# The last edge batch moved into the expert block, with the first half's routing between its steps

**Trace summary.** How to read it: one execution, slowest core, us unless ns; L and a number is a source line. 1 busy time by engine, 2 the same in 40 slices (tenths; PEclk the granted TensorE clock), 3 DMA queues, 4 the chain that set the end, 5 groups by cost and what they waited for, 6 DMA issues and landing times. The chain is left out here.

```text
span 2446.8 us, 64993 instructions
## 1 busy us (share of the span) xinstructions
PE 2206.8 (90%) x26460; PEld 1982.2 (81%) x26460; DVE 1971.5 (81%) x3210; ACT 1059.2 (43%) x2204; POOL 451.9 (18%) x421
## 2 busy tenths in 40 slices
PE   6999999999999999999999999999999976599782
PEld 3556678888888888889888888888888975599782
DVE  8776568999999999999989999999988867644455
ACT  4754414444444444444444444444434435455441
POOL 7261010000000000000000000000000006377331
PEclk9999999999999999999999999999999985599896
DMA  6112220111111111101111111111111313254555
GB/s 163 10 39 90 107 65 5 48 49 49 49 49 49 49 49 48 41 24 38 46 49 49 48 49 49 49 49 49 49 45 50 67 42 109 82 170 152 180 164 204
DMA packets 122111, 169.31 MB, mean 69 GB/s; under 512 B 10350, under 2 KB 97924, under 8 KB 121820
## 3 DMA queue, kind: packets, MB, share of 16 engines
q1 hardware_dynamic: 106044, 129.10, 18.6%
q0 software_dynamic: 15776, 36.02, 5.1%
HBM read 62.17 MB, written 102.90 MB: 67 GB/s over the span
## 5 line engine op out<-in xcount | busy, mean ns | idle before, releaser
L1038 PE MATMUL bank<-feat,a_high 128*128 128x256 f32 x4900 | 839.6, 294 | 1.2 <-DVE a_low L869 1.0
L1038 PEld LDWEIGHTS bank<-feat,a_high 128*128 128x128 f32 x4900 | 671.7, 192 | 1.9 <-issue 1.8
L869 DVE TENSOR_TENSOR a_low<-bank,a_high 128x512 fp32r<-128x512 f32 x625 | 423.1, 677 | 132.4 <-ACT a_high L966 132.1
L1038 PE MATMUL bank<-feat,a_low 128*128 128x256 f32 x2450 | 493.4, 283 | 0.2 <-issue 0.2
L966 ACT CAST a_high<-bank 128x512 fp32r<-128x512 f32 x625 | 365.4, 589 | 266.4 <-PE bank L1025 191.3
L878 DVE TENSOR_TENSOR acc<-acc,bank 128x512 f32<-128x512 f32 x625 | 418.5, 670 | 23.8 <-PE bank L1038 5.3
L1013 PE MATMUL bank<-hot_hi,hot_lo 64*64 64x98 f32 x12800 | 364.2, 251 | 47.0 <-DVE hot_hi L860 41.9
L1038 PEld LDWEIGHTS bank<-feat,a_low 128*128 128x128 f32 x2450 | 379.4, 191 | 0.1
L860 DVE TENSOR_TENSOR hot_hi<-hot_a,hot_b 128x1664 f32<-128x1664 bf16 x200 | 377.0, 1885 | 0.0
L1013 PEld LDWEIGHTS bank<-hot_hi,hot_lo 64*64 64x64 f32 x12800 | 287.5, 133 | 103.7 <-issue 56.4
L958 ACT COPY a_more<-bank 128x392 f32<-128x392 f32 x416 | 181.8, 489 | 349.8 <-PE bank L1013 349.8
(11 more groups left out here) (256 smaller groups left out, 2543.3 us busy)
## 6 DMA issues: line engine op xcount, KB each, us to landing
dispatched<-blank SPq DMA_DIRECT2D x26, 2080.0 KB, 12.5
rows<-dispatched SPq DMA_DIRECT2D x114, 130.0 KB
feat<-feat_rows SPq DMA_DIRECT2D x25, 512.0 KB, 4.2
feat_rows<-feat_out SPq DMA_DIRECT2D x24, 512.0 KB, 2.8
later_rows<-results SPq DMA_DIRECT2D x18, 640.0 KB, 5.9
out<-acc SPq DMA_DIRECT2D x9, 640.0 KB
acc<-in_x SPq DMA_DIRECT2D x2, 2048.0 KB, 19.0
later_rows<-in_w SPq DMA_DIRECT2D x16, 256.0 KB, 4.1
```

What stands on the lines that cost most here:

```text
L869: nc.vector.tensor_tensor(a_low[:, slot, :, 0:w, :].rearrange("p u t (e l) -> p (t e) u l", e=2), ab[slot][:, 0:w * 2 * P].rearrange("p (h ...
L1038: last = nc.tensor.matmul(ob[slot][:, t * D:(t + 1) * D], a[:, slot, u, t, :], feat[:, s, u, h, :], start=m == 0, stop=m == len(products) - 1)
```

**Old kernel.**

| | before |
|---|---|
| profiled execution, its own time | 2448.53 us (span 2446.8 us) |
| PE busy | 2206.8 us (90%) |
| DVE busy | 1971.5 us (81%) |
| ACT / POOL busy | 1059.2 us / 451.9 us |
| granted PE clock, 600 to 1200 us / 2025 to 2090 us / 2200 to 2300 us | 1.00 / 0.50 / 0.93 |
| VectorE idle before L869, all batches | 132.4 us, 132.1 of it for `a_high` |

**Computes.**

```python
N, D, E = 6250, 256, 206250                     # nodes, width, edges (sorted by dst)
xn = layernorm(x)
f = (xn - mean(xn, 0)) / (std(xn, 0, ddof=1) + 1e-4)
gnn = segment_sum(edge_weight[:, None] * f[src], dst, N) @ W + b
k, v = instance_norm(heads of xn @ Wk.T), instance_norm(heads of xn @ Wv.T)
mix = ((xn @ Wq.T) @ (k.T v) / N) @ Wout.T + b_out          # 8 heads of 64
x = x + gnn + mix
t = layernorm(x)                                            # tokens of the expert stage
p = softmax(t @ router.T); rw, re = top_k(p, 2); rw /= rw.sum(-1)
y = t + sum(rw_e * (gelu(t @ w1[e] + b1[e]) @ w2[e] + b2[e]))   # 8 experts
out = x + y
```

**Modification.** The edge block now runs 24 of the 25 batches, and the check for left-over edges follows them. The last batch runs in the expert block: its 25 steps on TensorE, ScalarE and VectorE have the pieces of chunks 0, 1 and 2 between them, at the steps of `ROUTED`, with turns two, kept rows three and logits four steps behind the rows. The weights are cut after the batch. In all batches the first one-hots of the batch after next are made one step earlier, and in the last two steps TensorE multiplies before it turns the next batch's first blocks. The buffers and banks are laid out anew so that both phases can live together.

```diff
+Pieces = namedtuple("Pieces", "stats root coef rows choice second rank place")
+ROUTED = (Pieces(2, 4, 5, 6, 14, 15, 18, 20), Pieces(7, 9, 10, 11, 20, 21, 23, None), Pieces(12, 14, 15, 17, None, None, None, None))
+TURN_LAG, KEEP_LAG, LOGIT_LAG = 2, 3, 4
+BIAS_STEP = 1
...
+LastBatch = namedtuple("LastBatch", "at slot_of freed srcs blocks feat loaded loads high low ab ob turned high_made low_made done added")
...
-        HOT_B_STEP, HOT_A_STEP = 20, 21
+        HOT_B_STEP, HOT_A_STEP, NEXT_STEP = 20, 21, 22
...
-            for g in range(BATCHES):
+            for g in range(BATCHES - 1):
...
-                            if k == STEPS - 2:
+                            if k == NEXT_STEP:
                                 low_hot(g + 2, s, 0)
-                            if k == STEPS - 1:
+                            if k == NEXT_STEP + 1:
                                 high_hot(g + 2, s, 0)
...
-                        for to in coming(g, s, k, ahead):
-                            turn(*to)
+                        if k + AHEAD < STEPS:
+                            turn(g, s, k + AHEAD)
                         multiply(g, s, k, turn_)
+                        if k + AHEAD >= STEPS:
+                            for to in coming(g, s, k, ahead):
+                                turn(*to)
...
-        left_over(nc, sem, acc=acc, found=found, node=node, start_f=start_f, area=a_more, records=records, feat_rows=feat_rows,
+        left_over(nc, sem, acc=acc, found=found, node=node, start_f=start_f, area=wide_area, records=records, feat_rows=feat_rows,
                   start_rows=start_rows, bank=bank)
+    return LastBatch(late_at, slot_of, freed, srcs, a_t[0], feat[:, 0, :, :, :], f_in[0], (BATCHES - 1) // 2 * 16 + 16, a_high, a_low,
+                     ab, ob, a_turned, high_made, low_made, o_done, o_added)
...
+            def block_low(k):
+                slot, w = last.slot_of(k), last.srcs(k)
+                dve.wait_ge(last.high_made, FINAL * STEPS + k + 1)
+                dve.wait_ge(last.done, last.freed(FINAL, k))
+                nc.vector.tensor_tensor(last.low[:, slot, :, 0:w, :].rearrange("p u t (e l) -> p (t e) u l", e=2),
+                                        last.ab[slot][:, 0:w * 2 * P].rearrange("p (h u l) -> p h u l", h=2 * w, u=2),
+                                        last.high[:, slot, :, 0:w, :].rearrange("p u t (e l) -> p (t e) u l", e=2).bitcast(F32),
+                                        ALU.subtract).then_inc(last.low_made, 1)
+
+            def add_sums(k):
+                slot, w = last.slot_of(k), last.srcs(k)
+                dve.wait_ge(last.done, FINAL * STEPS + k + 1)
+                to = acc[:, 2 * k:2 * k + w, :].rearrange("p t d -> p (t d)")
+                nc.vector.tensor_tensor(to, to, last.ob[slot][:, 0:w * D], ALU.add).then_inc(last.added, 1)
...
+            for k in range(STEPS):
+                if k + 2 < STEPS:
+                    block_low(k + 2)
+                add_sums(k)
+                for c, at in enumerate(ROUTED):
+                    if k == at.stats:
+                        dve.wait_ge(last.added, FINAL * STEPS + k + 1)
+                        statistics(c)
+                    if k == at.coef:
+                        coefficients(c)
+                    if k == at.place:
+                        place(c)
+                    if k == at.choice:
+                        choose_first(c)
+                    if k == at.second:
+                        choose_second(c)
+                if k == BIAS_STEP:
+                    cut_biases()
+            dve.wait_ge(last.added, ALL_STEPS)
+            dve.wait_ge(logit, HALVES[0][1])
+            place(1)
+            choose(2)
+            statistics(3)
+            place(2)
+            turns(0)
+            coefficients(3)
+            for n in range(8):
+                low_weights(n)
+            statistics(4)
+            choose(3)
+            place(3)
+            coefficients(4)
+            for n in range(8, 2 * EXPERTS):
+                low_weights(n)
+            statistics(5)
+            choose(4)
+            place(4)
+            coefficients(5)
+            choose(5)
+            place(5)
             turns(1)
...
+            def block_turn(k):
+                slot = last.slot_of(k)
+                pe.wait_ge(last.low_made, last.freed(FINAL, k))
+                for h in range(2 * last.srcs(k)):
+                    ins = nc.tensor.transpose(last.ab[slot][:, h * P:(h + 1) * P],
+                                              last.blocks[:, 4 * k + h, :, :].rearrange("p r i -> p (r i)"), ident[:, :])
+                ins.then_inc(last.turned, 1)
+
+            def block_multiply(k):
+                slot = last.slot_of(k)
+                if k == 0:
+                    pe.wait_ge(last.loaded, last.loads)
+                pe.wait_ge(last.low_made, FINAL * STEPS + k + 1)
+                pe.wait_ge(last.added, last.freed(FINAL, k))
+                for t in range(last.srcs(k)):
+                    products = [(a, u, h) for a, h in ((last.high, 0), (last.high, 1), (last.low, 0)) for u in range(2)]
+                    for m, (a, u, h) in enumerate(products):
+                        ins = nc.tensor.matmul(last.ob[slot][:, t * D:(t + 1) * D], a[:, slot, u, t, :], last.feat[:, u, h, :],
+                                               start=m == 0, stop=m == len(products) - 1)
+                ins.then_inc(last.done, 1)
+
             pe.wait_ge(made, 13)
-            for c in range(CHUNKS_OF):
+            for k in range(STEPS):
+                if k + 2 < STEPS:
+                    block_turn(k + 2)
+                block_multiply(k)
+                for c, at in enumerate(ROUTED):
+                    if 0 <= k - at.rows - LOGIT_LAG < TURN_PAIRS[c]:
+                        logits(c, k - at.rows - LOGIT_LAG)
+                    if 0 <= k - at.rows - TURN_LAG < TURN_PAIRS[c]:
+                        turn_pair(c, k - at.rows - TURN_LAG)
+                    if k == at.rank:
+                        rank_rows(c)
+            for i in range(STEPS - ROUTED[2].rows - LOGIT_LAG, TURN_PAIRS[2]):
+                logits(2, i)
+            rank_rows(2)
+            for c in range(3, CHUNKS_OF):
                 turn_rows(c)
                 rank_rows(c)
+            pe.wait_ge(last.added, ALL_STEPS)
...
+            def block_high(k):
+                slot, w = last.slot_of(k), last.srcs(k)
+                act.wait_ge(last.turned, FINAL * STEPS + k + 1)
+                act.wait_ge(last.done, last.freed(FINAL, k))
+                nc.scalar.copy(last.high[:, slot, :, 0:w, :].rearrange("p u t (e l) -> p (t e) u l", e=2),
+                               last.ab[slot][:, 0:w * 2 * P].rearrange("p (h u l) -> p h u l", h=2 * w, u=2)
+                               ).then_inc(last.high_made, 1)
+
+            for k in range(STEPS):
+                if k + 2 < STEPS:
+                    block_high(k + 2)
+                for c, at in enumerate(ROUTED):
+                    if 0 <= k - at.rows - KEEP_LAG < TURN_PAIRS[c]:
+                        keep(c, k - at.rows - KEEP_LAG)
+                    if 0 <= k - at.rows < TURN_PAIRS[c]:
+                        rows_pair(c, k - at.rows)
+                    if k == at.root:
+                        deviation(c)
+                    if k == at.choice:
+                        exponentials(c)
+            exponentials(2)
+            deviation(3)
+            act.wait_ge(last.done, ALL_STEPS)
+            for n in range(8):
                 weights(n)
-            for c in range(1, CHUNKS_OF):
-                deviation(c)
-                exponentials(c - 1)
-                normalise(c)
-                for n in WEIGHTS_AT[c]:
-                    weights(n)
-            exponentials(CHUNKS_OF - 1)
+            normalise(3)
+            deviation(4)
+            exponentials(3)
+            normalise(4)
+            for n in range(8, 2 * EXPERTS):
+                weights(n)
+            deviation(5)
+            exponentials(4)
+            normalise(5)
+            exponentials(5)
             y_high_part(0)
             y_high_part(1)
             gelu(0)
```

More of the change, by code:

```diff
@@ L22 @@
 from concourse import mybir
+from collections import namedtuple
 from contextlib import ExitStack
@@ L165, in build @@
         mixing.close()
-        edge_phase(nc, sem, acc=acc, wide_area=wide_area, node=node, node_i=node_i, start_f=start_f, start_i=start_i,
+        last = edge_phase(nc, sem, acc=acc, wide_area=wide_area, node=node, node_i=node_i, start_f=start_f, start_i=start_i,
                    iota_lo=iota_lo, iota_b=iota_b, iota_a=iota_a, ident=ident, records=records, feat_rows=feat_rows,
@@ L170, in build @@
         edges.close()
-        expert_phase(nc, sb, sem, acc=acc, w12=w12, wr=wr, b12=b12, ident=ident, eps=eps, bank=bank, out=out,
+        expert_phase(nc, sb, sem, last, acc=acc, w12=w12, wr=wr, b12=b12, ident=ident, eps=eps, bank=bank, out=out,
```

(104 more changed lines are left out.)

42 lines of the change are left out of this document (15 added, 27 removed).

**After the run.** The edit saved 1.4% of the run time.

The changed kernel takes 2411.51 us (median of 3 runs, 2410.22 to 2415.53) against 2446.27 us: ratio 0.9861, 95% interval 0.9831 to 0.9892, 34.8 us faster. The profiled execution took 2415.53 us, with a span of 2413.7 us.

What follows compares the result with a forecast made beforehand. The prediction took TensorE to set the edge phase's pace, with batch-end waits on the path. 2446.3 less 36 us at the batch ends plus 4 us for the moved last batch gave 2414 us, range 2390 to 2440 us.

Steps and rivals of the forecast that it cites:

- TensorE sets the pace and idles at the batch ends: Edge phase: TensorE busy 574.04 of 600 us, VectorE 549.12; most TensorE idling comes at batch ends, 65.7 us over 24.
- The size of the gain at the batch ends, 36 us of a possible 65.7 us: Batch ends: a little over half of the waits comes back, 1.5 us at each end, minus 36 us.
- The fear that VectorE, nearly full there, would only pass the wait on: Batch ends: VectorE's bursts move the wait to low parts, nothing comes back; with a costlier last batch 2458 us; slower 0.05.
- both edits give time back: Batch ends: one-hot wait of 41.9 us and turn waits of 11.9 plus 11.9 us both lie on the path.
- the move of the last batch gains nothing: Last batch and routing: longer batch against shorter routing behind it, plus 2 to 5 us, summed as plus 4.
- the last batch was put at 20 us longer: Last batch, with two and a half chunks routed among its steps: 20 us longer, from added TensorE work and VectorE stalls.
- the routing behind it was put at 18 us shorter: Routing behind the last batch: shrinks by only about 18 us, since third chunk's choice, turn tables and second half stay serial.
- The 15 us for turns and logits: Last batch on TensorE: twelve pairs of tiles, each with logits and turns, add an estimated 15 us at full clock.
- loads seven and eight wait for buffers that VectorE frees late: Routing behind the last batch: these loads wait for late-freed buffers, one reason it shrinks by only about 18 us.
- the second half stays serial: Routing behind the last batch: the whole second half stays serial, one reason the rest shrinks by only about 18 us.

**Why the prediction was right, and where its terms were off.**

The main cause of the 34.8 us is one edit at the batch ends: the first weighted one-hot of the batch after next is made one step earlier. Alone on the kernel before, it measured 52.1 us less (2395.6 against 2447.71 us); TensorE's idle time ahead of the one-hot products fell from 47.0 to 0.8 us. The rest of the change gives nothing: the new order of TensorE makes no clear difference beside the early one-hot, and the move of the last batch costs 12.1 us.

- **That TensorE sets the pace and idles at the batch ends: right.** In a steady stretch of 600 us it was busy for 574.04 us before and for 590.86 us after, and VectorE's busy time rose with it from 549.12 to 559.97 us.
- **The size of the gain at the batch ends, 36 us of a possible 65.7 us: too small.** The 24 batches end 53.2 us earlier, and both edits of the batch ends, without the move, measured 47.4 us less. The fear that VectorE, nearly full there, would only pass the wait on was wrong for the earlier one-hot: it filled VectorE's own idle time, whose waits for high parts fell from 132.4 to 95.5 us, and no new wait appeared.
- **That both edits give time back: wrong for one of them.** The prediction added the waits at the turns to those at the one-hot and put one price on the pair. With multiplications ahead of the turns alone the kernel took 2466.73 us, 19.0 us more. VectorE's one-hot sets when the next batch's products can start, so the 23.8 us saved at the turns were waited for at the one-hot (65.5 us instead of 41.9 us), and behind the single longer wait the clock fell (under 1.00 in the 6 us behind it at 18 of 23 batch ends, before at 3). With the one-hot early, the order gives next to nothing: 2400.34 us with both edits, 2395.6 us with the early one-hot alone, with intervals of the ratios that overlap (0.9785 to 0.9817 and 0.9768 to 0.9801). From one batch end to the next it mostly took 64.93 us before, 63.05 us with the early one-hot alone and 62.97 us with both: with the order changed too, TensorE comes to the one-hot earlier and waits 0.77 us for it, 17.9 us in all (rows below). The 7.0 us between the two profiled executions lie elsewhere: 3.0 us at the end of batch 23, after single batches that took longer with both edits (one 66.55 us, at a granted clock of 0.97), and 3.8 us in the expert stage, whose code is the same. What causes those stays open.
- **That the move of the last batch gains nothing: right in sign, but sized at 4 us.** The move without the batch-end edits measured 12.1 us more than before (2459.84 us). Its parts: the last batch was put at 20 us longer and is 36.4 us longer (80.6 against 44.2 us); the routing behind it was put at 18 us shorter and is 21.0 us shorter (125.0 against 104.0 us). TensorE was fuller in that batch than the prediction had it: 43.54 of 44.20 us, where 45.13 of 49.00 us was a window that reaches beyond the batch. PE's busy time in the batch rose by 26.1 us and its idle time by 10.3 us. The 15 us for turns and logits was a fair price at full clock: the chain of waits has 0.79 us of logits and 0.49 us of turns a pair there, 15.4 us for twelve. What was missing is a ScalarE that stands in line for the exponentials while TensorE needs a copy behind them (waits of 4.54 and 3.51 us) and the half clock behind each wait. An estimate: a mean clock of 0.88 over 80.6 us is 19.3 us at half clock, which cost 9.7 us; with the 15.4 us that is 25.1 of the 26.1 us. With the exponentials, and the pieces that need them, one step later, 11.2 us of this stretch were gone, and the kernel took 2399.21 us (against 2444.17 us for the kernel before, measured with it).
- **That loads seven and eight wait for buffers that VectorE frees late: right.** Behind two low parts of weights the chain has a load of 3.17 us, and the rows of chunk 3 start 5.0 us after their coefficients are there (2014.47 against 2009.52 us).
- **That the second half stays serial: right, but not that it grows.** From its first turn to the first low part it took 63.2 us and takes 74.9 us. The last eight weights are now cut in it, where it had none before: on the chain they take 6.7 us (2043.64 to 2050.34 us), 3.42 us of it a load. They stand, with the statistics of chunk 5, ahead of the choice of chunk 4, and TensorE waits 13.97 us ahead of the rank product of that chunk where it waited 4.76 us before. The new order also waits for each chunk's places before the next chunk's coefficients, so the turns of chunks 4 and 5 start 3.61 and 3.04 us late, where they followed at once before. The first rank product waits less, 4.71 instead of 9.30 us. These differences make 11.3 of the 11.7 us, and the 11.7 us are most of the 15.4 us lost between batch 23 and the expert stage. The order behind the batch was not tried on its own, so this cause is read from the rows and not shown by a run; with the pieces taken out of the batch the second half took 74.3 us, so it isn't the interleaving that makes it longer.
- **Interleaving itself pays.** With all routing behind the last batch the kernel took 2425.34 us, some 15 us more than the changed kernel by the ratios to the kernel before (0.9922 against 0.9861).

One batch end on VectorE and TensorE, with the early one-hot alone, where TensorE comes to the one-hot 0.4 us after it is made, and then with both edits, where it waits:

```profile
1264.11 1.89 DVE L860 TENSOR_TENSOR hot_hi<-hot_a,hot_b 128x1664 f32<-128x1664 bf16 x1
1266.42 0.90 PE L1013 MATMUL bank<-hot_hi,hot_lo 64*64 64x98 f32 x32
```

```profile
1266.82 1.89 DVE L860 TENSOR_TENSOR hot_hi<-hot_a,hot_b 128x1664 f32<-128x1664 bf16 x1
1268.85 0.90 PE L1013 MATMUL bank<-hot_hi,hot_lo 64*64 64x98 f32 x32 [0.77 <-DVE hot_hi L860]
```

The two loads on the chain of the changed kernel (start, duration, what), the first ahead of the second half and the second inside it:

```profile
2010.75 3.17 DMA raw_w<-in_w
...
2045.56 3.42 DMA raw_w<-in_w
2049.00 0.63 ACT w_high L1986
```

TensorE's waits in the second half of the changed kernel's routing, and the same place before:

```profile
2060.20 0.23 PE L1821 MATMUL bank<-mask,upper 128*128 128x64 bf16 x1 [13.97 <-DVE mask L1601]
2063.76 1.09 PE L1791 MATMUL bank<-ident,later_rows 128*128 128x128 f32 x4 [3.04 <-ACT later_rows L1954]
```

```profile
2101.18 0.23 PE L1737 MATMUL bank<-mask,upper 128*128 128x64 bf16 x1 [4.76 <-DVE mask L1566]
...
2101.56 1.09 PE L1725 MATMUL bank<-ident,later_rows 128*128 128x128 f32 x4
```

That the time predicted, 2414 us, lies 2.5 us from the measured one is in part luck: two sizes erred against each other, 36 us instead of 47 us gained at the batch ends, 4 us instead of 12 us lost by the move.

**What to carry to other kernels.**

At the seam of a software pipeline, ask which product of which engine the next round's first work waits for, and make that one earlier; reordering TensorE, the engine that waited, only moved its wait here and joined two short ones into one longer one. When a stage moves between the steps of another, price three things: its work on the engine that is full, each place where an engine's program order puts a foreign wait ahead of something that the full engine needs soon, and what the order of the remaining work now serialises. Measure the parts of a combined change alone: here one edit carried more than the whole result.

**What the runs showed of the hardware that was not expected.**

At each end of a batch the kernel before has TensorE wait 0.99 us ahead of the turns and then, after some work, 1.81 us ahead of the one-hot products, and the 32 matmuls behind the second wait took 0.90 us. When multiplying ahead of the turns joined the two waits into one of 2.85 us, the same matmuls took 1.58 or 1.59 us at 9 of the 23 batch ends, at a granted clock of 0.50, which is the lower of the two levels, 1.2 GHz. At 9 further ends they took 0.90 us and the clock fell behind them, so that it was under 1.00 within the 6 us behind the wait at 18 of 23. The shorter wait is not always free of it: that was so at 3 of the 23 batch ends of the kernel before, one of them this (columns as in the windows above):

```profile
1888.00:1891.00 3.00, 2.67 (x41) 2.58 (x42) 2.62 (x5) 1.46 (x3) 0.00 (x0) 0.71 1.07 334
```

With the waits of 0.77 to 0.79 us that both edits leave, and with those of 0.99 us that the early one-hot alone leaves, the clock stayed at 1.00 in the 6 us behind every one. PE's busy time rose by 27.1 us for the same instructions with the joined wait. The Trainium skill, page "TensorE: Matmul & The Clock Gate", section "Part 1: The HAM clock gate", names two states of the clock, 1.2 and 2.4 GHz; the windows here agree, with 0.50 behind the joined wait and 1.00 in the steady stretch.

In the last batch of the changed kernel the wait of 4.54 us was followed by the lower clock too: in the chain of waits a turn and its 12 products took 3.41 us behind it (0.85 and 2.56 us) and 1.86 us two steps later (0.44 and 1.42 us):

```profile
1948.93 0.85 PE bank L1885 x4
1949.78 2.56 PE bank L1898 x12
...
1956.87 0.44 PE bank L1885 x4
1957.31 1.42 PE bank L1898 x12
```

So the wait of 4.54 us cost TensorE more than its own length: these two pieces alone took 1.55 us more behind it.
